# Mixture of experts inside an adaptive-layer-norm block: the second expert projection as three products of split operands, the gate as one ScalarE function

**Profiler page.** The page is one execution under the profiler, slowest core; times in us unless marked ns, Lnnn a source line. Parts: engine busy times, 40 slices in busy tenths (PEclk is TensorE's granted clock), DMA queues, the critical chain, the costliest instruction groups (busy, mean ns, idle before and its releaser), DMA issues. The chain is left out here.

```text
span 1830.2 us, 28070 instructions
## 1 busy us (share of the span) xinstructions
PE 1549.6 (85%) x8660; PEld 1021.0 (56%) x8661; DVE 1350.8 (74%) x2590; ACT 642.1 (35%) x1109; POOL 705.7 (39%) x708
## 2 busy tenths in 40 slices
PE   5479998899999889999988999999738999999700
PEld 0356665556566556666655666654436666666400
DVE  5477779876777977677896776776486777777588
ACT  1114454343454443435543334455101222332100
POOL 3113354442434434245344324445234222222175
PEclk9799999899999989999998999999857999999955
DMA  7644343534334253533434433241292443334399
GB/s 272 222 144 139 121 124 109 148 105 144 92 121 145 81 162 103 169 90 117 152 111 124 150 115 110 87 121 47 87 393 75 127 128 128 128 126 126 107 361 347
DMA packets 133471, 263.53 MB, mean 144 GB/s; under 512 B 15960, under 2 KB 69720, under 8 KB 132336
## 3 DMA queue, kind: packets, MB, share of 16 engines
q1 hardware_dynamic: 112368, 189.76, 32.5%
q0 software_dynamic: 11808, 40.90, 7.2%
q10 hardware_dynamic: 9184, 31.46, 4.3%
HBM read 176.03 MB, written 86.03 MB: 143 GB/s over the span
## 5 line engine op out<-in xcount | busy, mean ns | idle before, releaser
L767 DVE TENSOR_REDUCE neg_max<-ring 128x1 f32<-128x512 f32 (+3 forms) x768 | 404.7, 549 | 49.2 <-PE ring L537 32.5
L664 ACT ACTIVATE probs<-ring 128x1024 f32<-128x1024 f32 (+3 forms) x384 | 310.8, 811 | 235.6 <-PE ring L567 173.3
L532 PE MATMUL ring<-stack_t 96*128 96x512 f32 (+3 forms) x768 | 301.5, 415 | 9.5 <-DVE parts L834 9.5
L509 PE MATMUL ring<-w_parts,h_hi 128*128 128x384 f32 x1024 | 277.4, 352 | 2.1 <-DMA w_parts<-w_dram 1.9
L993 POOL TENSOR_TENSOR rope_a<-rope_a,rope_b 128x256 f32<-128x256 f32 x128 | 127.5, 996 | 392.1 <-DVE rope_b L853 392.1
L562 PE MATMUL ring<-stack_t 128*128 128x512 f32 (+3 forms) x768 | 255.7, 400 | 7.7 <-ACT probs L664 3.4
L978 POOL TENSOR_TENSOR prob_sum<-prob_sum,probs 128x1024 f32<-128x1024 f32 (+3 forms) x128 | 232.6, 1817 | 25.7 <-ACT probs L664 24.5
L532 PEld LDWEIGHTS ring<-stack_t 96*128 96x128 f32 x768 | 147.8, 197 | 154.0 <-issue 66.0
L509 PEld LDWEIGHTS ring<-w_parts,h_hi 128*128 128x128 f32 x1024 | 184.0, 195 | 3.1 <-DVE h_lo L827 3.0
L509 PE MATMUL ring<-w_parts,h_lo 128*128 128x384 f32 x512 | 174.5, 341 | 0.0
L583 PE MATMUL y_ps<-probs,v_tok 128*32 128x512 f32 (+3 forms) x1536 | 168.2, 511 | 2.3 <-ACT probs L664 2.3
(11 more groups left out here) (151 smaller groups left out, 2258.5 us busy)
## 6 DMA issues: line engine op xcount, KB each, us to landing
stack_t<-stack_dram SPq DMA_DIRECT2D x384, 128.0 KB, 3.0
stack_dram<-parts SPq DMA_DIRECT2D x64, 512.0 KB, 2.7
w_parts<-w_dram SPq DMA_DIRECT2D x32, 768.0 KB, 6.5
y_dram<-y_sb SPq DMA_DIRECT2D x80, 256.0 KB, 2.0
x_in<-x SPq DMA_DIRECT2D x32, 256.0 KB, 3.3
x<-x SPq DMA_DIRECT2D x32, 256.0 KB, 3.2
x_dram<-x SPq DMA_DIRECT2D x32, 256.0 KB, 2.9
h_dram<-h SPq DMA_DIRECT2D x32, 256.0 KB, 2.0
```

What stands on the lines that cost most here:

```text
L509: mm = nc.tensor.matmul(ring[:, BANK[use], 0:384], lhs[:, c, cols], rhs[:, c, :], start=(k == 0), stop=(k == len(products) - 1))
L532: mm = nc.tensor.matmul(ring[:, BANK[use], 0:width], stack_t[0:MROW, i % 2, 0, h, qt * P:qt * P + P], stack_t[0:MROW, i % 2, 1, h, kc * 51 ...
L664: nc.scalar.activation(probs[:, step % PROBS, :, q0:QC], ring[:, bank:bank + 2, q0:QC], ACT.Exp)\
L767: nc.vector.tensor_reduce(neg_max[:, which, t, h:h + 1], ring[:, BANK[use], 0:width], AX.X, ALU.max, negate=True).then_inc(s_max, 1)
```

**Old kernel.**

| | before |
|---|---|
| time, median of 3 runs | 1834.26 us (1832.96 to 1844.22) |
| profiled execution: time, span | 1832.07 us, 1830.2 us |
| busy in the span: PE, DVE, ACT, POOL | 85%, 74%, 35%, 39% |
| 1440 to 1680 us (slots only): PE busy, granted clock | 100%, 1.00 |
| 1620 to 1680 us: PE, DVE, ACT, POOL busy | 60.00, 45.03, 17.67, 16.27 us |
| 1740 to 1760 us (last stage): PE busy, DMA share | 0.00 us, 0.97 |

**Task.**

```python
def _L0_ffn_ref(x, Wg, balance_bias, W1, W2):
    xf = x.reshape(-1, D)                                   # 4096 x 512
    gate_scores = jax.nn.sigmoid(xf @ Wg.T + balance_bias)
    topk_scores, topk_idx = jax.lax.top_k(gate_scores, 2)
    topk_scores = topk_scores / (topk_scores.sum(-1, keepdims=True) + 1e-06)
    combine = jnp.zeros((T, E), xf.dtype).at[jnp.arange(T)[:, None], topk_idx].add(topk_scores)
    h = jax.nn.silu(jnp.einsum('td,edh->teh', xf, W1))
    out = jnp.einsum('teh,te,ehd->td', h, combine, W2)
    return out.reshape(B, S, D)

x = L0_attn_x                                               # 4 x 1024 x 512
h = _layernorm(x) * (1 + ca) + sa
x = x + ga * _L0_attn_ref(h, L0_attn_W_qkv, L0_attn_W_o)
h = _layernorm(x) * (1 + cb) + sb
x = x + gb * _L0_ffn_ref(h, L0_ffn_Wg, L0_ffn_balance_bias, L0_ffn_W1, L0_ffn_W2)
```

**Patch.** The second projection multiplies `f32r` operands, three products for each of its two 128-row pieces, in place of one f32 product: high part times high part, high times low, low times high. The high part of an operand is its copy into an `f32r` tile, and the low part the operand less the high part. ScalarE copies the expert's W2 (128 x 1024 a slot) and the transposed hidden values into high parts, VectorE subtracts to get the low ones; both are made for slot s-2, while TensorE multiplies slot s-3. The gate becomes one ScalarE Silu from PSUM to `hid`, and VectorE's three gate instructions go. The wait for W2 moves from TensorE to ScalarE. The tiles of the last stage come to lie in the space of W1.

```diff
@@ -1211,18 +1211,20 @@
             xg = sb("xg", [P, 4, D])
             idx = sb("idx", [P, 4], i32)
             xg_t = sb("xg_t", [P, 2, C, P])
-            e_neg = sb("e_neg", [P, 2, F])
-            den = sb("den", [P, 2, F])
             hid = sb("hid", [P, 2, F])
-            hid_t = sb("hid_t", [P, 2, F // P, P])
+            hid_hi = sb("hid_hi", [P, 2, F // P, P], f32r)
+            hid_lo = sb("hid_lo", [P, 2, F // P, P], f32r)
+            w2_hi = sb("w2_hi", [P, 2, F // P, D], f32r)
+            w2_lo = sb("w2_lo", [P, 2, F // P, D], f32r)
             y_sb = sb("y_sb", [P, 4, D])
 
             idx_ready = sem("idx_ready")
             xg_in = [sem(f"xg_in{k}") for k in range(4)]
             y_out = [sem(f"y_out{k}") for k in range(4)]
-            xt_ps_r, xt_read, up_r, exp_r, den_r, rec_r, hid_r, ht_ps_r, ht_read, y_ps_r, y_read = (
-                sem(n) for n in ("xt_ps_r", "xt_read", "up_r", "exp_r", "den_r", "rec_r", "hid_r", "ht_ps_r", "ht_read",
-                                 "y_ps_r", "y_read"))
+            xt_ps_r, xt_read, up_r, hid_r, ht_ps_r, hid_hi_r, hid_lo_r, y_ps_r, y_read = (
+                sem(n) for n in ("xt_ps_r", "xt_read", "up_r", "hid_r", "ht_ps_r", "hid_hi_r",
+                                 "hid_lo_r", "y_ps_r", "y_read"))
+            w2_hi_r, w2_lo_r = sem("w2_hi_r"), sem("w2_lo_r")
 
             with ExitStack() as inner:
                 def ips(name, shape):
@@ -1264,8 +1266,7 @@
 
                     @block.tensor
                     def _(pe):
-                        for k in range(2):
-                            pe.wait_ge(w_in[k], 16)
+                        pe.wait_ge(w_in[0], 16)
 
                         def body(s, k, ages):
                             if 0 in ages:
@@ -1295,19 +1296,23 @@
                                                              ident_f[:, :])
                                 mm.then_inc(ht_ps_r, 1)
                             if 3 in ages:
-                                e = pe.value_load(expert_of[0:1, ds(s - 3, 1)], min_val=0, max_val=E - 1)
                                 j = (k + 1) % 2
-                                pe.wait_ge(ht_read, s - 2)
+                                pe.wait_ge(hid_lo_r, s - 2)
+                                pe.wait_ge(w2_lo_r, s - 2)
                                 pe.wait_ge(y_read, PRIMED + s - 4)
-                                for c in range(F // P):
-                                    mm = nc.tensor.matmul(yo_ps[:, j, :], hid_t[:, j, c, :],
-                                                          w2_sb[:, ds(e, 1), c, :].squeeze(1),
-                                                          start=(c == 0), stop=(c == F // P - 1))
+                                products = [(lhs, rhs, c) for c in range(F // P)
+                                            for lhs, rhs in ((hid_hi, w2_hi), (hid_hi, w2_lo), (hid_lo, w2_hi))]
+                                for n, (lhs, rhs, c) in enumerate(products):
+                                    mm = nc.tensor.matmul(yo_ps[:, j, :], lhs[:, j, c, :], rhs[:, j, c, :],
+                                                          start=(n == 0), stop=(n == len(products) - 1))
                                 mm.then_inc(y_ps_r, 1)
                         steps(pe, body)
 
                     @block.scalar
                     def _(act):
+                        nc.scalar.preload_act_table(ACT.Silu)
+                        act.wait_ge(w_in[1], 16)
+
                         def body(s, k, ages):
                             if 0 in ages:
                                 j = k % 2
@@ -1316,20 +1321,23 @@
                                     act.wait_ge(up_r, s - 1)
                                 nc.scalar.copy(xg_t[:, j, :, :].rearrange("p c n -> p (c n)"), xt_ps[:, j, :])\
                                     .then_inc(xt_read, 1)
+                            if 2 in ages:
+                                e = act.value_load(expert_of[0:1, ds(s - 2, 1)], min_val=0, max_val=E - 1)
+                                j = k % 2
+                                if 3 in ages:
+                                    act.wait_ge(y_ps_r, PRIMED + s - 4)
+                                nc.scalar.copy(w2_hi[:, j, :, :], w2_sb[:, ds(e, 1), :, :].squeeze(1)).then_inc(w2_hi_r, 1)
                             if 1 in ages:
                                 j = (k + 1) % 2
                                 act.wait_ge(up_r, s)
                                 if 3 in ages:
-                                    act.wait_ge(den_r, s - 2)
-                                nc.scalar.activation(e_neg[:, j, :], up_ps[:, j, 0:F], ACT.Exp, scale=-1.0)\
-                                    .then_inc(exp_r, 1)
+                                    act.wait_ge(ht_ps_r, s - 2)
+                                nc.scalar.activation(hid[:, j, :], up_ps[:, j, 0:F], ACT.Silu).then_inc(hid_r, 1)
                             if 2 in ages:
                                 j = k % 2
                                 act.wait_ge(ht_ps_r, s - 1)
-                                if 3 in ages:
-                                    act.wait_ge(y_ps_r, PRIMED + s - 4)
-                                nc.scalar.copy(hid_t[:, j, :, :].rearrange("p c n -> p (c n)"), ht_ps_[:, j, 0:F])\
-                                    .then_inc(ht_read, 1)
+                                nc.scalar.copy(hid_hi[:, j, :, :].rearrange("p c n -> p (c n)"), ht_ps_[:, j, 0:F])\
+                                    .then_inc(hid_hi_r, 1)
                         steps(act, body)
 
                     @block.vector
@@ -1337,18 +1345,18 @@
                         dve.sem_inc(y_read, PRIMED)
 
                         def body(s, k, ages):
-                            if 1 in ages:
-
-                                j = (k + 1) % 2
-                                dve.wait_ge(exp_r, s)
-                                nc.vector.tensor_scalar_add(den[:, j, :], e_neg[:, j, :], 1.0).then_inc(den_r, 1)
-                                dve.wait_ge(den_r, s)
-                                nc.vector.reciprocal(den[:, j, :], den[:, j, :]).then_inc(rec_r, 1)
-                                dve.wait_ge(rec_r, s)
-                                if 3 in ages:
-                                    dve.wait_ge(ht_ps_r, s - 2)
-                                nc.vector.tensor_tensor(hid[:, j, :], den[:, j, :], up_ps[:, j, 0:F], ALU.mult)\
-                                    .then_inc(hid_r, 1)
+                            if 2 in ages:
+                                e = dve.value_load(expert_of[0:1, ds(s - 2, 1)], min_val=0, max_val=E - 1)
+                                j = k % 2
+                                dve.wait_ge(w2_hi_r, s - 1)
+                                nc.vector.tensor_tensor(w2_lo[:, j, :, :], w2_sb[:, ds(e, 1), :, :].squeeze(1),
+                                                        w2_hi[:, j, :, :].bitcast(f32), ALU.subtract).then_inc(w2_lo_r, 1)
+                            if 2 in ages:
+                                j = k % 2
+                                dve.wait_ge(hid_hi_r, s - 1)
+                                nc.vector.tensor_tensor(hid_lo[:, j, :, :].rearrange("p c n -> p (c n)"), ht_ps_[:, j, 0:F],
+                                                        hid_hi[:, j, :, :].rearrange("p c n -> p (c n)").bitcast(f32),
+                                                        ALU.subtract).then_inc(hid_lo_r, 1)
                             if 3 in ages:
                                 dve.wait_ge(y_ps_r, PRIMED + s - 3)
 
@@ -1369,10 +1377,8 @@
                             sp.wait_ge(y_out[k], PRIMED + 16 * (SLOTS // 4))
 
 
-            ya = sb("ya", [P, 4, D])
-            yb = sb("yb", [P, 4, D])
-            xr = sb("xr", [P, 4, D])
-            res = sb("res", [P, 4, D])
+            w1_space = w1_sb[:, :, :, :].rearrange("p e c f -> p (e c f)").rearrange("p (k t d) -> p k t d", k=8, d=D)
+            ya, yb, xr, res = (w1_space[:, k, :, :] for k in range(4))
             yab_in = [[sem(f"y{n}_in{k}") for k in range(4)] for n in "ab"]
             xr_in = [sem(f"xr_in{k}") for k in range(4)]
             out_s = [sem(f"out_s{k}") for k in range(4)]
```

**Effect.** Change in run time: -1.5%.

| | before | after |
|---|---|---|
| time, median of 4 runs each | 1837.74 us (1832.96 to 1844.22) | 1807.46 us (1803.27 to 1810.71) |
| ratio, 95% interval | | 0.9849 [0.9822, 0.9877] |
| profiled execution: time, span | 1832.07, 1830.2 us | 1803.27, 1801.5 us |

The account below looks back on a forecast made before the run. The prediction took TensorE to bound the slots: 0.33 to 0.36 us saved a slot, over 80 slots 26 to 29 us, likeliest 28, off 1834 gives 1806 us, range 1797 to 1822.

Parts of the forecast that it names:

- The bound: In the slots: TensorE's busy time fills the 4.10 us of a slot, at a granted clock of 1.00.
- The price of a product: W2 product in the slots: six f32r products take 1.36 to 1.39 us in place of 1.72.
- What comes in stays off the path: In the slots: ScalarE's at most 2.93 us and VectorE's some 2.8 stay below the new 3.75; TensorE shouldn't wait.
- The sum: Whole kernel: 1834 us less 26 to 29 over 80 slots, likeliest 28, gives 1806 us.
- The way to a slower kernel: In the slots: table reloads make ScalarE's step 4.4 us, kernel 1858 us; slower by over 1% had 0.08.

**Why the prediction was right.**

**The cause.** TensorE paced the slots before and paces them after, and its W2 product became shorter: one f32 product in two pieces cost 1.72 us a slot, six f32r products cost 1.39. A slot went from 4.13 us on average (309.77 / 75) to 3.77 (283.00 / 75); 0.33 of these 0.36 us are the product's, and 0.03 the gate's, since a slot with the gate alone changed took 4.10. That it is the products' own time is shown by leaving some out while ScalarE and VectorE make all parts as before: with four in place of six a slot took 3.31 us, with two 2.85, 0.23 us less for each, and the kernel 1766 and 1729 us (the latter in one run) in place of 1807.

**The bound** (TensorE fills the slots, nothing else sets their pace). After the change this was right: TensorE is busy 283.00 of 283.00 us over 75 slots and waits for nothing in them. Before the change it was right but for 2 us in 75 slots: TensorE was busy for 309.77 of 309.77 us too, but one W2 product in four was 0.10 us longer, which went away when the gate alone was changed.

**The price of a product** (taken from the same scheme in the attention, 0.173 us for 384 columns, so 1.36 to 1.39 us for six of 512). Right at its upper figure: each product left out gave 0.231 us back, so six cost 1.39 us, and a slot gained 0.33 us, the lower end of the 0.33 to 0.36 that was forecast. In the timeline the six seem to take 1.47 us, since the first of them takes 0.31, but it also starts 0.14 us behind the transposes ahead of it and the f32 product 0.21; the two nearly cancel. The Trainium skill says under "FP8 and Floating Point Precision", TensorE Precision Notes, that a true FP32 product takes 4 passes, high and low parts each with each. The trace agrees roughly: the f32 product takes 0.86 us for each 512-column piece (1.72 / 2), 3.7 times the 0.23 us of an f32r product; the change does three of the four by hand.

**What comes in stays off the path** (ScalarE at most 2.93 us, VectorE at most 2.8 us a slot). Right: by the lengths of their records they take 2.38 and 2.33 us, and with two products a slot of 2.85 us still did not wait for them.

**The step that was missed: the gate was given no value in time.** The sum had 26 to 29 us from 80 shorter W2 products and nothing else. With the gate alone changed, the kernel became 5 us faster (2 to 9), and the slots' stage in its trace 6.07 us shorter: 4.05 at the start and the end, where TensorE had waited for `hid`, and 2.02 within the slots. The stage of the changed kernel is another 24.37 us shorter, less than the 26 to 29: the 75 slots in full overlap gave 24.75, but the first and last steps took 0.4 us more, where among others TensorE waits 1.31 us for the last `hid_lo`. Together these are the 30.44 us by which the stage became shorter. So the forecast of 28 us held in part by luck: the product gave less than the sum had for it, and the gate made up for it.

**The gate's larger part is not its own gain.** With the split products alone and the old gate, the kernel took 1868.6 us against 1834.6 before, 2% slower: VectorE, with the old gate's three instructions and the two new subtractions, was busy for 334 of 341 us, and a slot took 4.55 us. The two halves don't add: 0.3% faster and 2% slower alone, 1.5% faster together. The prediction subtracted the gate's three instructions from VectorE's work and stayed below TensorE's time by that; it did not say that the product's gain hangs on it.

**The way to a slower kernel** (ScalarE reloads its table at each change between Silu and copy) did not come about: one table load of 1.28 us in the whole stage, before the first slot. The Trainium skill says under "ScalarE: Activation LUTs", Table sets: the hidden batching unit, that cheap functions such as copy are in every table set; the trace agrees, with 80 Silus among 240 copies and that one load.

**What to carry to other kernels.**

Where one engine has no gap over many steps, price the change by that engine's starts (not by its records' lengths), times the number of steps, and add what the pipeline's first and last steps wait for. Then lay the new load of every other engine beside the new, shorter step: a change that frees the bounding engine by loading another may need a second change, worth little alone, that unloads that other one. Leaving out part of the bounding work, with all else kept, shows how far the next limit lies: here a slot fell from 3.77 to 2.85 us, and still nothing but TensorE was felt.

**What had not been expected of the hardware.**

- From the first f32r product behind a transpose to the next lie 0.31 to 0.32 us, and from each one behind it 0.23, in the three kernels here where TensorE does not wait in the slots (six, four and two products). It starts 0.07 us earlier behind the transposes than an f32 product does, so it costs little more than the others.
- VectorE's instructions overlap by 0.08 to 0.09 us when the second needs nothing of the first; the pair of reciprocal and product, where it does, lies 0.03 us apart (in the kernel with the split products and the old gate: 1600.80 + 1.75 to 1602.58).
- With two products a slot, GpSimd's issues of the gather became longer, 1.26 us in place of 0.98: its busy time over 75 slots rose from 83.5 to 105.8 us, while VectorE and ScalarE did the same work in less time and the DMA share rose from 0.42 to 0.57. The slots did not wait for it; its cause was not tried.
